# Beta applied to the rows of grams and of turned keys instead of to the keys, with the last projections ahead of the first dots

**Trace summary.** The page is one execution under the profiler, slowest core; times in us unless marked ns, Lnnn a source line. Parts: engine busy times, 40 slices in busy tenths (PEclk is TensorE's granted clock), DMA queues, the critical chain, the costliest instruction groups (busy, mean ns, idle before and its releaser), DMA issues.

```text
span 725.0 us, 12016 instructions; the slowest of 8 cores (720.4 to 725.0 us)
## 1 busy us (share of the span) xinstructions
PE 599.8 (83%) x3724; PEld 410.8 (57%) x3724; DVE 494.2 (68%) x1388; ACT 321.6 (44%) x818; POOL 361.9 (50%) x913
## 2 busy tenths in 40 slices
PE   8997668888888888888888868797677898889997
PEld 6343357677777766877777742464553345564333
DVE  6999277888888998888888975437596045482112
ACT  3775233554455555545555515316524651451211
POOL 9557375787777788877777740140070600200000
PEclk9999677999999999999999979977667687799999
DMA  3224000000000000000000005052000000633510
GB/s 105 66 73 167 0 1 1 2 1 1 2 1 1 2 1 1 2 1 2 2 1 2 1 0 203 14 183 74 1 0 1 12 2 1 210 122 125 205 58 8
DMA packets 12672, 30.04 MB, mean 41 GB/s; under 512 B 2576, under 2 KB 9360, under 8 KB 10304
## 3 DMA queue, kind: packets, MB, share of 16 engines
q1 hardware_dynamic: 12608, 29.26, 12.3%
HBM read 29.13 MB, written 0.13 MB: 40 GB/s over the span
## 4 chain that ended last, share of the span: by engine, by line
PE 47%; DVE 17%; POOL 15%; issue 10%; ACT 9%; DMA 0%; POOLq 0%; ACTq 0%; SPq 0%; DVEq 0%
PE PS L1125 6%; PE PS L1212 4%; PE PS L1600 4%; PE PS L1222 4%; PE PS L1183 3%; PE PS L1488 3%; POOL scratch L477 2%; DVE PS L1737 2%; PE PS L1344 2%; PE PS L1579 2%; ACT scratch L840 2%; DVE scratch L1986 2%; PE PS L1533 2%; POOL scratch L649 2%; POOL scratch L650 2%
## 5 line engine op out<-in xcount | busy, mean ns | idle before, releaser
L1161 PE MATMUL PS<-scratch 128*128 128x128 f32 x512 | 68.1, 283 | 4.3 <-POOL scratch L619 3.1
L1183 PE MATMUL PS<-scratch 128*128 128x72 f32 x252 | 43.4, 295 | 30.4 <-ACT scratch L840 30.4
L1161 PEld LDWEIGHTS PS<-scratch 128*128 128x128 f32 x512 | 64.7, 199 | 6.3 <-issue 3.5
L1725 DVE TENSOR_TENSOR scratch<-PS,scratch 128x512 f32<-128x512 f32 x64 | 43.8, 684 | 27.2 <-issue 17.2
L1183 PEld LDWEIGHTS PS<-scratch 128*128 128x128 f32 x252 | 34.1, 196 | 45.7 <-ACT scratch L840 45.7
L1125 PE MATMUL PS<-xT,scratch 128*128 128x512 f32 x128 | 59.2, 610 | 0.1
L1737 DVE TENSOR_TENSOR PS<-scratch,PS 128x96 f32<-128x96 f32 (+1 forms) x192 | 52.4, 273 | 6.6
L1709 DVE SCALAR_TENSOR_TENSOR scratch<-PS,cw,scratch 128x511 f32<-128x511 f32 (+2 forms) x72 | 49.1, 744 | 9.7 <-ACT scratch L801 9.7
L840 ACT ACTIVATE scratch<-PS 128x256 f32<-128x256 f32 x63 | 24.4, 388 | 61.2 <-PE PS L1194 61.2
L1194 PE MATMUL PS<-ident,scratch 128*128 128x128 f32 x126 | 25.7, 287 | 26.7 <-DVE scratch L1790 26.7
L1737 DVE TENSOR_TENSOR scratch<-scratch,PS 128x256 f32<-128x256 f32 (+1 forms) x128 | 44.3, 346 | 0.0
(11 more groups left out here) (290 smaller groups left out, 1622.9 us busy)
## 6 DMA issues: line engine op xcount, KB each, us to landing
scratch<-w_gate_up SPq DMA_DIRECT2D x10, 1024.0 KB, 9.8
scratch<-w_qkva SPq DMA_DIRECT2D x32, 128.0 KB, 2.0
kept<-w_gate_up SPq DMA_DIRECT2D x4, 1024.0 KB, 6.2
scratch<-w_down SPq DMA_DIRECT2D x10, 128.0 KB, 7.9
kept<-w_o SPq DMA_DIRECT2D x1, 1024.0 KB, 9.5
kept<-slots SPq DMA_DIRECT2D x1, 1024.0 KB, 5.1
KQ<-w_gate_up SPq DMA_DIRECT2D x1, 1024.0 KB, 5.7
VO<-w_gate_up SPq DMA_DIRECT2D x1, 1024.0 KB, 5.6
```

The source lines that it names most:

```text
L1161: ins = nc.tensor.matmul(PS[:, DOT_FIRST[m % 2], :].rearrange("p (a t s) -> p a t s", t=C, s=HALF)[:, :, :, s], pick[:, s, :], own_block[: ...
L1183: ins = nc.tensor.matmul(eff[:, :, HG * g:HG * (g + 1)], WT[:, o % 2, g], GM[:, o % 2, g, :, :, c0:c0 + C + 1], start=True, stop=True)
L1725: nc.vector.tensor_tensor(out=N[m % 3][:, :, :, 0:2 * QUAD], in0=PS[:, DOT_FIRST[m % 2], :].rearrange("p (y n c) -> p y n c", y=2, n=NP), ...
```

**Old kernel.**

- median of 3 runs: 723.55 us (721.13 to 723.83)
- the profiled execution's own time: 726.79 us
- its span, slowest core: 725.0 us (the cores: 720.4 to 725.0)
- granted TensorE clock, mean of each core: 0.905 to 0.918
- PE busy: 599.8 us, 83%
- VectorE busy: 494.2 us, 68%
- ScalarE busy: 321.6 us, 44%
- GpSimd busy: 361.9 us, 50%
- first to last start of the blocks' error writes (line 1790): 101.0 to 427.8 us

**Task.**

```python
q = silu(dconv(x @ Wq)); k = silu(dconv(x @ Wk)) * DK ** -0.5; v = silu(dconv(x @ Wv))
a = sigmoid(x @ Wa + ba)
beta = sigmoid(x @ Wb + bb)              # one number per token and head
def step(S, ins):
    err = einsum('bhvk,bhk->bhv', S, kt) - vt
    Sn = at[..., None] * S - bt[..., None, None] * err[..., None] * kt[:, :, None, :]
    ot = einsum('bhvk,bhk->bhv', Sn, qt)
```

**Change tried.** Beta stays in float32 in 8 rows. Three matmuls spread it over the partitions in the layouts of a chunk's later grams and turned keys (one per group of four heads) and of the own grams. VectorE masks each with the partition's own token and sums, which leaves one column per gram. ScalarE takes these columns as the scale of the copies of grams and turned keys out of PSUM, which it made before with a constant scale or none. The keys are copied with heads interleaved (KI) by ScalarE, in place of the copy of the spread beta, and VectorE's eight products are gone. TensorE computes both own grams after unit 20, each into a bank of its own, and then projects units 21 to 23 ahead of the first dots and the later grams. The three loads of beta's bias become one, without a wait for GpSimd's memset, and GpSimd's memsets and copies for the three-part form are gone.

```diff
-SPREADS = {5: 0, 6: 1, 7: 2, 9: 3, 11: 4, 13: 5, 15: 6, 17: 7}
+ROWS_AFTER = {2: 0, 7: 1, 14: 2}
+COLUMNS_AFTER = {2: 0, 8: 1, 14: 2}
...
-        one_head = wo_mem.bitcast(BF16)[0:BROWS, 0:H * P].rearrange("r (h c) -> r h c", h=H)
-        beta_parts = wo_mem.bitcast(BF16)[0:BROWS, H * P:H * P + L]
-        wb_rows = wo_mem[:, (H * P + L) // 2:(H * P + L) // 2 + KT * BROWS].rearrange("p (k r) -> p k r", k=KT)
-        betaT = wo_mem[0:BROWS, H * P:H * P + L].rearrange("p (b t) -> p b t", b=B)
+        head_rows = wo_mem[0:H, 0:3 * P].rearrange("r (j c) -> r j c", j=3)
+        betaT = wo_mem[0:H, 3 * P:3 * P + L]
+        beta_terms = wo_mem[:, 3 * P + L:3 * P + 2 * L]
...
+            for g in range(GN):
+                nc.gpsimd.tensor_scalar(head_rows[:, g].rearrange("r (t h) -> r t h", h=HG),
+                                        ident[0:H, HG * g:HG * (g + 1)].unsqueeze(1).to_broadcast([H, CH, HG]), S2, None,
+                                        ALU.mult).then_inc(constants_ready, 1)
+            nc.gpsimd.tensor_scalar(head_rows[:, 2].rearrange("r (g t h) -> r g t h", g=GN, h=HG),
+                                    ident[0:H, 0:H].rearrange("r (g h) -> r g h", g=GN).unsqueeze(2).to_broadcast([H, GN, 2 * C, HG]),
+                                    S2, None, ALU.mult).then_inc(constants_ready, 1)
...
-            def spread_kept(n):
-                act.wait_ge(beta_spread, n + 1)
-                nc.scalar.activation(KB[:, n // HG, :, n % HG], PS[:, BETA_BANK, :], ACT.Copy).then_inc(beta_spread_kept, 1)
+            def interleave_keys(n):
+                act.wait_ge(silu_ready, 2 * n + 1)
+                nc.scalar.activation(KI[:, n // HG, :, n % HG], KQ[:, 0, n, 0:L], ACT.Copy).then_inc(keys_interleaved, 1)
...
-                nc.scalar.activation(raw[:, p % 2], PS[:, EARLY_GRAMS if p < 2 else GRAM_BANK, 0:2 * HG * 2 * C],
-                                     ACT.Copy).then_inc(own_gram_kept, 1)
+                nc.scalar.activation(raw[:, p % 2], PS[:, EARLY_GRAMS + p if p < 2 else GRAM_BANK, 0:2 * HG * 2 * C],
+                                     ACT.Copy, scale=beta_cols[:, GN * NCH + p:GN * NCH + p + 1]).then_inc(own_gram_kept, 1)
...
-                    ins = nc.scalar.activation(GM[:, o % 2, g, :, h, 0:n], grams[:, :, h], ACT.Copy, scale=own_h[:, h:h + 1])
+                    ins = nc.scalar.activation(GM[:, o % 2, g, :, h, 0:n], grams[:, :, h], ACT.Copy,
+                                               scale=own_beta[:, (o * GN + g) * HG + h:(o * GN + g) * HG + h + 1])
...
-                    ins = nc.scalar.activation(KBT[:, n], PS[:, GRAM_BANK, n // HG * P:(n // HG + 1) * P], ACT.Copy,
-                                               scale=own_h[:, n % HG:n % HG + 1])
+                    ins = nc.scalar.activation(KIT[:, n], PS[:, GRAM_BANK, n // HG * P:(n // HG + 1) * P], ACT.Copy,
+                                               scale=own_beta[:, o * NP + n:o * NP + n + 1])
...
-                if u in SPREADS:
-                    spread_kept(SPREADS[u])
+                if u == 21:
+                    act.wait_ge(beta_columns_ready, 1)
+                    own_gram(0)
+                    own_gram(1)
                 if u < 3 * H:
                     start_conv(u)
                 if u == BETA_AFTER:
                     beta_sigmoid()
-                if u == 21:
-                    own_gram(0)
-                if u == 22:
-                    own_gram(1)
+                if 4 <= u < 4 + 2 * H and u % 2 == 0:
+                    interleave_keys(u // 2 - 2)
...
-            def spread_beta(n):
-                pe.wait_ge(beta_ready, 1)
-                wait(pe, beta_spread_kept, n)
-                nc.tensor.matmul(PS[:, BETA_BANK, :], one_head[:, n, :], beta_parts[:, :], start=True,
-                                 stop=True).then_inc(beta_spread, 1)
+            def beta_rows(j):
+
+                pe.wait_ge(beta_sigmoid_ready, 1)
+                wait(pe, beta_terms_ready, j)
+                pe.wait_ge(constants_ready, 11)
+                nc.tensor.matmul(PS[:, BETA_BANK, :], head_rows[:, j], betaT, start=True,
+                                 stop=True).then_inc(beta_rows_ready, 1)
...
-                wait(pe, own_gram_kept, p)
+                wait(pe, own_gram_kept, p if p >= 2 else 0)
+                if p == 1:
+                    pe.wait_ge(beta_terms_ready, 3)
...
             def first_grams(u):
 
                 if u == 20:
+                    pe.wait_ge(keys_interleaved, H)
                     pe.wait_ge(decay_ready, H)
-                    pe.wait_ge(beta_keys_ready, H)
                     pe.wait_ge(silu_ready, 2 * H)
                     own_gram(0)
-                if u == 21:
                     own_gram(1)
+                if u == 23:
                     pe.wait_ge(pickers_ready, C // 2)
                     pe.wait_ge(conv_ready, 19)
                     dots_first(0)
                     pe.wait_ge(conv_ready, 20)
                     dots_second(0)
-                if u == 22:
                     later_gram(0, 0, 2)
-                if u == 23:
                     later_gram(0, 1, 2)
                     pe.wait_ge(conv_ready, 23)
                     dots_first(1)
...
                     wait(pe, decay_ready, u)
                     project(at_, DECAY_BANK, decay_projected)
                     continue
-                if u in SPREADS:
-                    spread_beta(SPREADS[u])
                 wait(pe, conv_ready, u - 5)
                 project(at_, u % 6, qkv_projected)
                 if u == BETA_AFTER:
                     project_beta()
+                if u in ROWS_AFTER:
+                    beta_rows(ROWS_AFTER[u])
                 first_grams(u)
...
-            def split_beta():
-
-                dve.wait_ge(beta_sigmoid_ready, 1)
-                row, second, third = betaT[:, 0], slice(32, 64), slice(64, BROWS)
-                me.link(nc.vector.tensor_copy(beta_parts[:, :], row))
-                me.link(nc.vector.tensor_tensor(out=row, in0=row, in1=beta_parts[:, :], op=ALU.subtract))
-                me.link(nc.vector.tensor_copy(beta_parts[second, :], betaT[second, 0]))
-                me.link(nc.vector.tensor_copy(beta_parts[third, :], betaT[third, 0]))
-                me.link(nc.vector.tensor_tensor(out=betaT[third, 0], in0=betaT[third, 0], in1=beta_parts[third, :], op=ALU.subtract))
-                nc.vector.tensor_copy(beta_parts[third, :], betaT[third, 0]).then_inc(beta_ready, 1)
-
-            def beta_keys(h):
-                dve.wait_ge(beta_spread_kept, h + 1)
-                dve.wait_ge(silu_ready, 2 * h + 1)
-                part = KB[:, h // HG, :, h % HG]
-                nc.vector.tensor_tensor(out=part, in0=part, in1=KQ[:, 0, h, 0:L], op=ALU.mult).then_inc(beta_keys_ready, 1)
+            def beta_columns(j):
+
+                n = CH if j < GN else 2 * C
+                own_token = by_token if j < GN else own_16
+                dve.wait_ge(beta_rows_ready, j + 1)
+                nc.vector.tensor_tensor(out=beta_terms.rearrange("p (o s) -> p o s", s=n),
+                                        in0=PS[:, BETA_BANK, :].rearrange("p (o s) -> p o s", s=n),
+                                        in1=own_token.unsqueeze(1).to_broadcast([P, L // n, n]), op=ALU.mult).then_inc(beta_terms_ready, 1)
+                dve.wait_ge(beta_terms_ready, j + 1)
+                at_ = j * NCH
+                me.link(nc.vector.tensor_reduce(beta_cols[:, at_:at_ + L // n], beta_terms.rearrange("p (o s) -> p o s", s=n),
+                                                AX_X, ALU.add))
+                if j == GN:
+                    nc.vector.tensor_tensor(out=own_beta[:, :].rearrange("p (o g h) -> p o g h", g=GN, h=HG),
+                                            in0=beta_cols[:, 0:GN * NCH].rearrange("p (g o) -> p o g", g=GN).unsqueeze(3)
+                                            .to_broadcast([P, NCH, GN, HG]),
+                                            in1=own_h[:, :].unsqueeze(1).unsqueeze(1).to_broadcast([P, NCH, GN, HG]),
+                                            op=ALU.mult).then_inc(beta_columns_ready, 1)
             for u0 in range(0, 3 * H - 2, 2):
                 convolve(u0)
-                if u0 == 0:
-                    split_beta()
                 if u0 <= C - 2:
                     spread_pickers(u0)
-                if 4 <= u0 < 4 + 2 * H:
-                    beta_keys(u0 // 2 - 2)
+                if u0 in COLUMNS_AFTER:
+                    beta_columns(COLUMNS_AFTER[u0])
             dve.wait_ge(conv_ready, 3 * H - 2)
             me.link(nc.vector.memset(X, 0.0))
             build_dots(0)
```

More of the change, by code:

```diff
@@ L73 @@
 BETA_AFTER = 1
-BROWS = 96
 def wait(eng, sem, value):
@@ L127, in decoder_layer @@
         lngb = sb("lngb", [P, 2])
-        bb_sb = sb("bb_sb", [BROWS, 1])
+        bb_sb = sb("bb_sb", [H, 1])
+        beta_cols = sb("beta_cols", [P, 2 * GN * NCH])
```

(73 more changed lines are left out.)

**Estimate beforehand.** It took the front's chain to bound the gain, TensorE's stall, slow projection and sigmoid wait included, with the last convolution pair, inverse and block loop following unchanged: 723.55 - 11 + 1, about 713 us, range 705 to 720.

**Effect.** New time over old: 0.9888, so faster.

| | before | after |
|---|---|---|
| median | 722.34 us (720.29 to 723.83, 4 runs) | 714.25 us (4 runs: 713.85, 714.0 and 714.5, and one of 731.51 with four cores at a lower clock) |
| ratio, 95% interval | | 0.9888 (0.9851 to 0.9925) |
| profiled execution, its own time | 726.79 us | 714.5 us |
| its span, slowest core | 725.0 us | 712.7 us |
| spans of the eight cores | 720.4 to 725.0 us | 701.4 to 712.7 us |

The kernel is 8.1 us faster, 1.1%, and the interval of the ratio leaves 1 out. The ratio and its interval are of the runs without the lowered clock. The last three lines of the table are read core by core, from the first solve's start, the last start of the error write and the span; "behind the loop" is what follows that last start.

A forecast was written before the change was run, and what follows sets the result against it.

The forecast's parts named there:

- a front 11 us shorter: Ahead of the block loop: the stall, most of the slow projection and the wait for unit 23's sigmoid go, 11 us.
- 1 us given back: Loss of 1 us added to the forecast for new short waits.
- The stall: Ahead of the first own gram: TensorE's 5.20 us wait for the eighth product of keys and beta goes.
- The second half: Front, after the masked gram: 3.4 us of dots, their product on VectorE starting at about 78.4 instead of 89.34.
- unit 23's sigmoid: On ScalarE, ahead of the first dots' product on VectorE: the wait for it goes, part of the 11 us.
- The masked gram at about 75 us: Front, ahead of the first dots: masked gram put at about 75 us, against the dots' start at 80.38.
- Beta's cost on VectorE: Front: eight products, 8.8 us in all, leave VectorE; three products with a reduction come, 1.4 us apiece.
- 4 us either way: Start of the block loop: the clock there may shift the gain by 4 us either way.
- The rival: Block loop's start: idle TensorE falls to 0.50, 15 us of matmuls cost 15 us more, 728 us; slower 0.04.
- largest term: The 11 us taken off the chain in the front, ahead of the inverse and block loop.

**Why the prediction came out right, and where its steps were off.**

The forecast was 713 us, from a front 11 us shorter, with 1 us given back; the sum as it stands, 723.55 - 11 + 1, is 713.55. The kernel took 714.25 us, 8.1 us below the 722.34 us of before.

**The main cause of the gain is the order: TensorE projects the last three units before it needs the masked gram, instead of standing and then projecting them between grams, dots and convolutions.** With this alone, and beta left in the keys, the kernel took 713.6 us against 722.4 us before on the same chip (ratio 0.987, 0.9821 to 0.992); the whole change took 715.3 us there (0.9886, 0.9843 to 0.9929). Beta on the rows added nothing that can be measured.

**The stall.** The prediction said that the 5.20 us in which TensorE stood for the last product of keys and beta would go, and the clock of 0.50 (1.2 GHz) behind it. Both went. But they were the smaller part. With a stall put back into the kernel after, TensorE stood 3.7 us and one projection took 3.02 us, and the first solve moved by only 1.8 us (median of the cores without 0.81 in the front, 90.8 to 92.6 us; up to 2.6 us, since the kernel compared with has a gap of 0.8 us of its own).

**The way from the masked gram to the product of its dots.** The prediction put the masked gram at 75 us, and the first product of dots on VectorE 3.4 us behind it, at 78.4 instead of 89.34. The second half held: on one chip, on the slowest core of each kernel, the way from the finished mask to that product fell from 8.68 us (85.16 to 93.84) to 2.73 us (82.47 to 85.20). These are 5.95 us: the 1.73 us of unit 22's projection, 3.2 us of work on ScalarE and GpSimd that waited for it, and 1.0 us in the dots' matmuls, which ran at a higher clock. The prediction named unit 23's sigmoid there; the chain has ScalarE's first tap of unit 22, and behind it the sigmoid and the product of unit 20. With the order alone this way took 4.1 us (81.19 to 85.28), with the dots' matmuls at 3.8 us instead of 2.4.

**The masked gram at about 75 us is the step that failed.** It was done at 82.1 us in the kernel after. On one chip it moved from 85.16 to 82.47 us, by 2.7 us, where the prediction had counted on more than 5. So the front gave 8.6 us on the slowest cores (first product of dots at 93.84, then 85.20) and not 11. By the medians of the eight cores the first solve came 10.1 us earlier there (103.0 to 92.9 us), and by the medians of the cores without 0.81 in the front 8.6 us earlier (99.4 to 90.8, the latter with the gap of 0.8 us).

What the prediction left out is GpSimd's queue. The gram does not need the products of units 18 and 19, but GpSimd's program has them, and two steps of the decays, ahead of the mask. In the kernel after the gram was copied and ready at 77.3 us and the mask started at 81.46, and on every core of both traces of that kernel it waited more than 4 us. On a core without 0.81 the copies were done at 73.6 us, and the mask started at 77.72 and ended at 78.36. An estimate from these rows: with a free GpSimd it would have been done there at about 74.3 us (73.6, 0.07 for the hand-over from ScalarE, 0.64 for the mask), near the 75 of the prediction. No run put the mask first. The products in turn wait for VectorE's convolutions, which the projections feed, and two things made the projections late. They began at 12.6 us or later instead of 10.8 or 11.9. And where stretches at 0.81 fell into the front, TensorE started 41 matmuls between 40 and 60 us instead of 50: on cores without it the kernel after, with a gap of 0.8 us put into its projections, started its last projection's last matmul at 74.8 us instead of 80.3, and its first solve at 89.9 to 91.5 us instead of 94.0. The Trainium skill, "TensorE: Matmul & The Clock Gate", section "Seeing it yourself", tells of a peak-current limiter that takes a whole die to 13/16 of the clock. The traces agree on the level, 0.81; they differ on the reach, since in one execution cores 2, 3, 6 and 7 had it from 17 to 19 us on and cores 0, 1, 4 and 5 not at all.

**Beta's cost on VectorE.** The prediction put 1.4 us on each of the three masks and sums; 682 and 686 ns were measured, 4.1 us in all against 8.8 us saved. The sum was right and bought nothing: VectorE was fed by the projections, and idled 17.9 us for first taps instead of 9.7. Beta on the rows with the old order still stood 6.5 us for the masked gram, and started its first solve at 95.0 to 97.5 us, 3 us ahead of the kernel before and 5 us behind the new order. Its saving and the order's overlap. With both, and without 0.81, the first solve came 77.3 to 78.9 us after the first projection, the gap of 0.8 us included, against 78.6 us with the order alone, but the first projection began at 12.6 or 13.1 us against 10.8 or 11.9. What the rows may save behind the first projection, some 1 us by these figures, is spent ahead of it.

**The loop.** The prediction allowed 4 us either way for the clock at its start, and named as its rival a fall to 0.50 there. In the first trace of the kernel after, core 0 and core 2 started their first solve within 0.2 us of each other. From 98 to 112 and from 112 to 126 us core 0 had a clock of 0.88 and 1.00, core 2 of 0.63 in both, and core 2 left the loop at 425.1 us, core 0 at 418.3. When the kernel after ran again, its slowest core needed 335.6 us for a loop that took the median core 329.4. The rival was there on single cores, at 4 to 7 us over the median core and not 15, and since the slowest core counts it took back part of the front's gain. With the stall put back one core at full clock in the front needed 335.6 us too. The kernel with the order alone had no core above 330.5 us in its loop, in two traces, and the kernel before none above 330.4. Whether beta on the rows makes such cores more frequent is open: no run was made for it, and these traces are too few.

**Behind the loop.** The first pair of traces shows 12 us gained there (medians 297.2 and 285.4 us), which the prediction had not foreseen, and it was right not to. The kernel before, run again, needed 282.2 to 288.1 us behind the loop, as the kernel after did, with the same short stretches at 0.81; in its first trace 104 to 125 us of 0.81 had lain there. Six cores against two in one trace of the order alone showed the price of that, 12 us. So the total came near the forecast for a sum whose largest term was too big, by 2.4 us on the slowest cores and by 0.9 us by the medians on the same chip, with the rest given back in the loop: 1.8 us by the medians, where 1 us had been allowed for. The gain was 8.1 us where 10.5 had been forecast. That the total is off by 1.3 us only is in part luck: the kernel before came out at 722.34 us with a fourth run and not at 723.55, and the 75 us were put down without a working. What decides where 0.81 falls on a given chip was not found: a gap of 0.8 us ahead of the sixth unit didn't keep it away.

**What to carry to other kernels.**

When an in-order engine stands for the result of a chain on other engines, put ahead of the wait whatever of its own work has its inputs, and look above all at work that stands between the awaited result and its consumer: here, on the slowest cores, 5.95 us of the 8.6 us lay there (1.0 us of them by the clock), and the stall put back cost 1.8 to 2.6 us. Put the engine behind the wait in order too: an operation that others wait for gains nothing from inputs that are ready early while its own engine has other work queued ahead of it, here for more than 4 us. Before taking work off another engine to end a wait, try the reordering alone; here it did as much as both changes together. And before explaining a stage that gained without being touched, compare the granted clock by stretch on each core, and look at a second trace of the kernel before.

**What the runs showed of the hardware that was not expected.**

- The granted clock of 0.81 came in two manners. In the four traces from one chip it lay in one stretch of about 160 us, with short breaks, on a pair of cores (4 and 5, 6 and 7, 2 and 3), either from 17 to 23 us on or from about 462 us on. In the three traces from another it came in stretches of 5 to 15 us on all eight cores, three or four in the front and at most two behind the loop, besides a few of 1 to 3 us. A pair that had the long stretch in the front started its first solve 8 to 11 us later than its neighbours and lost up to 13 us more in the loop.
- VectorE's first normalizing steps slowed beside GpSimd's memsets. In the kernel after the 3.51 us memset runs from 4.36 to 7.87 us, and two steps that took 1.79 us on the slowest core before took 3.05 us (timeline of GpSimd, then of VectorE, kernel after):

```profile
4.36 3.51 POOL L600 MEMSET scratch<- 128x4096 f32 x1
```

```profile
6.33 3.05 DVE L1673 TENSOR_SCALAR scratch<-kept,mv,rstd 128x256 f32<-128x256 f32 x2
```

  This is where the later start of the projections, 12.6 us instead of 10.8 or 11.9, comes from by the trace; no run isolates it. The Trainium skill, "SBUF — State Buffer", section "SBUF: two separate sides", says that an operation of VectorE in a two-port mode and one of GpSimd take a shared pair of ports as an exclusive lock, so that one of them waits until the other's instruction ends. The trace agrees: on six of its eight cores the first step began at 5.98 to 7.26 us, took 755 to 2045 ns, and ended at 8.0 us all the same, some 0.14 us behind the memset. In the kernel before it ended at 6.9 us on seven cores, some 0.15 us behind an operation of GpSimd that ended at 6.74 us, so the wait itself isn't new; it came later and was longer.
